# Two masked attention layers: when v is weighed and copied, how its first groups are cut, and where one exponential stands

## The edit

The second and third groups of head 0's tiles become 4 and 9 tiles (they were 6 and 7). v of heads 2 and 3 is weighed at masks 26 and 44 (they were 30 and 46), and head 2's low part is taken at mask 36 (it was 35). Each of the four copies of a high part waits for one more pair of masks than the copy before it (before, the copies went two by two). The exponential of the last half's second group stands ahead of the last two of the eight normalisations of the tiles before it.

```diff
-        FIRST = (slice(0, 3), slice(3, 9), slice(9, NT))
+        FIRST = (slice(0, 3), slice(3, 7), slice(7, NT))
...
-        WEIGHED_AT, LOW_AT = (3, 30, 46), (17, 35, 53)
+        WEIGHED_AT, LOW_AT = (3, 26, 44), (17, 36, 53)
...
             for t in range(HALF):
+                if t == HALF - 2:
+                    grow(WHOLE + 1)
                 normalise(t, 0)
             for g in range(1, len(GROUPS)):
-                grow(WHOLE + g)
+                if g > 1:
+                    grow(WHOLE + g)
                 for t in range(HALF + GROUPS[g - 1].start, HALF + GROUPS[g - 1].stop):
                     normalise(t, g)
...
                     if h == 1:
-                        pool.wait_ge(far_mask_full, (WEIGHED_AT[0] + 1) // 2 + piece // 2)
+                        pool.wait_ge(far_mask_full, (WEIGHED_AT[0] + 1) // 2 + piece)
                     else:
-                        pool.wait_ge(mask_full, (WEIGHED_AT[h - 1] + 1 - NT) // 2 + piece // 2)
+                        pool.wait_ge(mask_full, (WEIGHED_AT[h - 1] + 1 - NT) // 2 + piece)
```

## The program it belongs to

```python
q = (h @ W).reshape(B, N, H, D)          # N = 2048, H = 4, D = 64
e = e_src[:, :, None, :] + e_dst[:, None, :, :]
e = jnp.where(e >= 0, e, ALPHA * e)
e = jnp.where(mask, e, NEG_INF)
attn = jax.nn.softmax(e, axis=2)
h_prime = jnp.einsum('bijh,bjhd->bihd', attn, q)
x = _layernorm(x + jax.nn.elu(h_prime.reshape(B, N, H * D)))
```

## Baseline

| | before |
|---|---|
| median of 3 runs | 391.87 us (391.8 to 393.31) |
| the profiled execution's own time | 390.79 us |
| its span (slowest core, core 6) | 389.0 us |
| spans of the 8 cores | 385.4 to 389.0 us |
| mean granted TensorE clock, 8 cores | 0.988 to 0.995 |
| TensorE matmul busy | 365.8 us (94%) |
| VectorE busy | 321.0 us (83%) |
| ScalarE busy | 309.6 us (80%) |
| GpSimd busy | 40.8 us (10%) |

### Its profile

The page is one execution under the profiler, slowest core; times in us unless marked ns, Lnnn a source line. Parts: engine busy times, 40 slices in busy tenths (PEclk is TensorE's granted clock), DMA queues, the critical chain, the costliest instruction groups (busy, mean ns, idle before and its releaser), DMA issues.

```text
span 389.0 us, 14039 instructions; the slowest of 8 cores (385.4 to 389.0 us)
## 1 busy us (share of the span) xinstructions
PE 365.8 (94%) x6103; PEld 301.8 (78%) x6103; DVE 321.0 (83%) x641; ACT 309.6 (80%) x440; POOL 40.8 (10%) x59
## 2 busy tenths in 40 slices
PE   7899878999999999999999989799999899999991
PEld 7676564777678667776786678698999899999991
DVE  1679839787886897888878987899999999699784
ACT  2666674688578666887897897899999999979994
POOL 0300100010111010101110111111001101100021
PEclk9999999999999999999999999999999999999996
DMA  7979998599697795697996645135302501400015
GB/s 206 302 143 281 207 250 211 168 242 187 163 272 192 142 264 165 177 282 169 259 203 118 176 83 111 53 99 85 72 17 58 114 3 17 46 5 3 5 49 173
DMA packets 49016, 56.16 MB, mean 144 GB/s; under 512 B 35949, under 2 KB 38202, under 8 KB 48570
## 3 DMA queue, kind: packets, MB, share of 16 engines
q1 hardware_dynamic: 48378, 53.66, 55.7%
q0 software_dynamic: 576, 1.60, 3.5%
HBM read 43.12 MB, written 2.14 MB: 116 GB/s over the span
## 4 chain that ended last, share of the span: by engine, by line
PE 71%; DVE 6%; issue 5%; ACT 4%; DMA 2%; POOL 1%; SPq 1%; POOLq 0%; DVEq 0%
PE acc L1227 28%; PE e_ps L399 16%; PE out_ps L453 6%; PE out_ps L445 6%; PE out_ps L446 6%; PE pT_ps L431 3%; PE x_ps L474 2%; DMA adj_in<-adj 2%; PE y_ps L382 2%; PE x_ps L464 1%; ACT x_all L1360 1%; PE acc L1231 1%; SPq L258 1%; ACT probs L603 1%; DVE probs L805 1%
## 5 line engine op out<-in xcount | busy, mean ns | idle before, releaser
L1227 PE MATMUL acc<-v,masks 128*128 128x65 f16 x4096 | 129.2, 193 | 3.7 <-issue 2.4
L1227 PEld LDWEIGHTS acc<-v,masks 128*128 128x128 fp8e4 x4096 | 128.3, 97 | 4.7 <-issue 2.8
L1326 ACT ACTIVATE masks<-probs,d_huge 128x2048 fp8e4<-128x2048 f32 (+1 forms) x60 | 102.3, 1791 | 0.0
L445 PE MATMUL out_ps<-h_hi,pT_hi 128*128 128x257 f16 x256 | 59.8, 274 | 0.9 <-ACT gat L619 0.9
L446 PE MATMUL out_ps<-h_lo,pT_hi 128*128 128x256 f16 x256 | 59.5, 273 | 0.0
L399 PE MATMUL e_ps<-xT_hi,y_hi 128*128 128x512 f16 x128 | 48.5, 379 | 1.0 <-DVE bankmax L780 0.9
L399 PE MATMUL e_ps<-xT_hi,y_lo 128*128 128x512 f16 x128 | 48.5, 379 | 0.0
L399 PE MATMUL e_ps<-xT_lo,y_hi 128*128 128x512 f16 x128 | 48.5, 379 | 0.0
L611 ACT ACTIVATE pT_hi<-pT_ps 128x512 f16<-128x512 f16 x64 | 38.0, 593 | 7.3 <-PE pT_ps L431 7.2
L780 DVE CUSTOM_DVE_ANT_0 probs<-e_ps,edge_bias 128x512 f32<-128x512 f32 x64 | 43.4, 681 | 0.1
L1453 DVE SCALAR_TENSOR_TENSOR masks<-masks,adjT 128x1024 int32<-128x1024 int32 (+1 forms) x40 | 40.2, 1006 | 1.8 <-ACT masks L1326 1.7
(11 more groups left out here) (156 smaller groups left out, 542.8 us busy)
## 6 DMA issues: line engine op xcount, KB each, us to landing
adj_in<-adj SPq DMA_DIRECT2D x32, 512.0 KB, 5.2
adjT_in<-adj_turned SPq DMA_DIRECT2D x32, 512.0 KB, 6.2
probs<-s_rows SPq DMA_DIRECT2D x24, 128.0 KB, 2.9
probs<-xT SPq DMA_DIRECT2D x4, 512.0 KB, 8.6
x_all<-x SPq DMA_DIRECT2D x4, 512.0 KB, 11.5
out<-x_all SPq DMA_DIRECT2D x16, 128.0 KB, 1.9
v<-values POOLq DMA_DIRECT2D x12, 130.0 KB, 3.9
q<-w SPq DMA_DIRECT2D x1, 512.0 KB, 4.8
```

Of the source, the lines that this page charges most:

```text
L445: nc.tensor.matmul(out_ps[:, 0:C + 1], w_hi, h3_hi[:, j, :], start=(j == 0), stop=False)
L1227: ins = nc.tensor.matmul(into, weights, v[:, h % 2, l, j, m], start=(first and unit == m == l == 0), stop=True, skip_group_check=True)
L1326: nc.scalar.activation(mask_bytes[:, slot(NT * h + j), 0, cols, j % 2], s_row, ACT.Relu, bias=d_huge[:, h, j:j + 1], scale=HUGE, saturate= ...
```

## Measured

The edit saved 0.84% of the run time.

The changed kernel took 389.14 us in the median (388.58 to 389.68, 4 runs) against 392.35 us (391.8 to 393.31, 4 runs) for the kernel before: ratio 0.9916, 95% interval 0.9888 to 0.9943. In a second comparison, beside more runs of the kernel before, the ratio was 0.9946 (0.9918 to 0.9973), a gain of 2.3 us where the first comparison had 3.2; the intervals overlap. Means and ratios leave out the executions in which a lower granted clock on one die made the time over 4% longer.

What follows compares the result with a forecast made beforehand. TensorE, busy nearly throughout the heads stage, then a chain of vector, scalar and GpSimd work were taken to bound the kernel. 0.95 + 0.3 + 0.8 = 2.05 us, from 391.87 to about 389.8 us, range 388.6 to 391.3.

Steps and rivals of the forecast that it cites:

- third term: In the heads stage, spreading the copies of v over four mask pairs should shorten some TensorE gaps: 0.8 us.
- The exponential ahead of two normalisations: At the end, the second group's exponential starts about 1.0 us earlier, after six normalisations instead of eight: worth 0.95 us.
- Four tiles instead of six in head 0's second group: At the start, TensorE waits 0.8 us for a low part; smaller high and low parts take 0.3 us off.
- The four gaps of 2.4 us follow the copies of v: TensorE's four "issue" gaps, 2.4 us in all, follow the copies of v and lie where DMA is busiest.
- Spreading the copies is what shortens the gaps: Spreading the copies of v over four mask pairs should shorten some of TensorE's gaps, taken as 0.8 us.
- The earlier weighing costs nothing, TensorE has 4 us to spare: Weighing v at mask 26 delays that cut to 296.8 us; TensorE needs it at about 300.6 us, so no cost.
- The slowest core gains most, since it has most gaps: Across the cores, the slowest has the most "issue" gaps on TensorE, so it gains most; no separate size given.

## Afterwards

### Why the prediction was right, and what stays unproven in its third term

The measured gain, 3.2 us and then 2.3 us in a second comparison, is about 1.0 us from the end of the kernel, 0.3 us from its first sums, and 1 us or more from shorter gaps on TensorE. The gaps come from the copies of v: with no copies at all they fell to 0.14 us a core, and with a head's four copies issued at once one core lost 5.04 us to them and the kernel became 1.1 us slower than before. In these gaps TensorE runs out of instructions: they come by DMA, 256 at a time, and the copies hold them up, as worked out below. The forecast, 389.8 us and about 2 us of gain, held; the point was 0.7 us above the 389.14 us measured. Of the 3.2 us a part is the first comparison's own: the kernel before took 392.45 us there in the mean of four runs, and 391.01 and 390.84 us in the two comparisons with 29 and 11 runs. Step by step:

- *The exponential ahead of two normalisations, 0.95 us.* Right. VectorE's idle time before the addition fell from 1.36 to 0.38 us, and the stretch from TensorE's sums of the second group to the last normalisation went from 9.38 to 8.41 us in the mean of the cores. TensorE's last sums did come just in time: VectorE took them up at 380.72 us, straight behind the second group's statistics.
- *Four tiles instead of six in head 0's second group, 0.3 us.* Right: from the first weighing to TensorE's start on that group 4.61 us became 4.34 us on every core, 0.27 us.
- *The four gaps of 2.4 us follow the copies of v.* Right, and shown by leaving the copies out and by bunching them. With only v's earlier weighing and the copies one by one the kernel took 389.80 us against 391.01 us; the 0.8 us of the forecast was a little small, 1.2 us (0.1 to 2.0 by the interval) was measured.
- *Spreading the copies is what shortens the gaps.* This step is not borne out. The forecast gave the whole 0.8 us to the spreading and none to the earlier weighing. With the copies two by two again and only the weighing early, 1.9 us of the 2.3 us stayed (1.3 us of it from the first two steps), and the gaps were 0.81 us a core against 0.71 and 0.98 us in two profiles of the full change. Spreading shortened the gaps behind head 1's copies from about 0.6 to 0.26 us a core. Behind head 2's copies the earlier weighing alone went with a fall from 0.67 to 0.13 us, probably because half of the copies then run ahead of the loads of the row terms of the logits, and with the spreading on top they were 0.50 us. What the spreading alone is worth in time is left open: 0.4 us, inside the uncertainty of about 0.9 us. So that the sum came out is in part luck: 0.8 us was about the size of both parts together, not shown for the one that it was given to.
- *The earlier weighing costs nothing, TensorE has 4 us to spare.* Right: the cut of masks 26 and 27 ended at 297.8 us, and TensorE waited for no mask there.
- *The slowest core gains most, since it has most gaps.* Right in direction. Over all runs of the second comparison the mean core span fell by 1.7 us (386.71 to 385.01) and the mean of the slowest core by 2.3 us (389.01 to 386.72).

What TensorE lacks in a gap can be worked out, though no row names it. In the profile of the changed kernel TensorE has 6103 matmuls and 6103 weight loads, and the row of the instruction queue moves its bytes in 48 packets:

```profile
PE 366.6 (95%) x6103; PEld 302.1 (78%) x6103; DVE 321.3 (83%) x641; ACT 309.5 (80%) x440; POOL 40.8 (11%) x59
...
q8 instruction: 48, 0.79, 0.9%
```

If these packets carry TensorE's instructions alone, that is 12206 / 48 = 254 instructions and 16.5 KB a packet, 65 bytes an instruction; and neighbouring gaps lie one packet apart, as in the kernel before on core 6:

```profile
268.22 4.03 PE L1227 MATMUL acc<-v,masks 128*128 128x65 f16 x128 [0.75 <-issue]
272.50 7.67 PE L1227 MATMUL acc<-v,masks 128*128 128x65 f16 x244 [0.25 <-issue]
```

128 matmuls and 128 weight loads are 256 instructions. The spacing holds throughout: between 248 and 313 us the eight profiled executions, eight cores each, have 44 pairs of successive gaps on a core, and 38 of them lie a whole multiple of 128 matmuls apart. The other six are 126 matmuls, each from a gap at 261.5 to 264.3 us to the next at 267.2 to 269.4 us.

The start times of the instruction queue's packets say the rest. Each is 16,384 bytes long, and they start 3.8 to 3.9 us apart in the median of each profile. In all 113 gaps between 248 and 372 us of these executions TensorE resumes 1.2 to 1.9 us after such a packet has landed; at a time chosen at random that would be so about once in six. On core 6 of the kernel with a head's four copies at once, packets start at 320.98, 324.73, 331.36 and 335.26 us: the third is 6.6 us behind the second, and it starts when the last packets of the copies end (331.37 us). TensorE resumes at 333.62 us, behind its gap of 1.17 us. The DMA queues of that core from 325.7 to 331.3 us, and then from 331.3 to 333.7 us (queue: packets, MB, share of the 16 engines' time):

```profile
q0 software_dynamic: 191, 0.53, 76.3%
```

```profile
q8 instruction: 1, 0.02, 2.5%
q0 software_dynamic: 1, 0.00, 0.1%
```

On core 6 of the kernel without copies, a packet of the instruction queue starts within that first stretch, at 327.69 us. The core's two other gaps (1.85 and 2.02 us) follow instruction packets that start 6.6 and 6.0 us behind the one before. So the gaps are TensorE's own next instructions arriving late, and the copies are what makes the costly ones late: without copies five gaps of 0.21 to 0.25 us are left on the eight cores. DMA engines need not be busy in the gap itself: from 332 to 334 us their share there is 0.00.

The DMA engines' load ahead of the gaps at 303.9 and 308.6 us in the kernel before, by stretch (busy us of PE, PEld, DVE, ACT and POOL behind the stretch's length, clock, DMA share, GB/s):

```profile
300.00:302.00 2.00, 2.00 (x73) 2.00 (x70) 2.00 (x3) 2.00 (x2) 0.70 (x2) 1.00 0.87 157
302.00:304.00 2.00, 1.91 (x64) 1.79 (x60) 2.00 (x3) 2.00 (x2) 0.66 (x2) 1.00 1.01 172
304.00:306.00 2.00, 1.45 (x48) 1.45 (x49) 2.00 (x3) 2.00 (x2) 0.00 (x0) 1.00 0.79 122
```

and for the changed kernel in the same stretch:

```profile
300.00:302.00 2.00, 2.00 (x72) 2.00 (x69) 2.00 (x3) 2.00 (x2) 0.49 (x1) 1.00 0.61 115
302.00:304.00 2.00, 1.49 (x50) 1.37 (x47) 2.00 (x3) 2.00 (x2) 0.49 (x1) 1.00 0.79 162
```

The share went from 0.87 and 1.01 to 0.61 and 0.79, and yet this core's two gaps here hardly shrank, from 1.41 to 1.27 us in sum: the mean load is a weak sign, the time of the instruction packet a strong one. The granted clock is 1.00 in both, so the gaps are no matter of the clock. The Trainium skill, "DMA: Bandwidth & Descriptors", section "Queues, rings and completion order", says that each DMA engine takes turns between the queues it has work for, a whole packet at a time; an instruction packet would then wait for a packet of the copies. The trace agrees that it waits, but not that one such turn is all: the packet at 331.36 us came about 2.8 us later than at the usual distance, and a packet of the copies took 0.36 us in the mean and 0.9 us at most. What makes up the rest is not shown. The Trainium skill, "Perfetto Trace Analysis", section "The 4-stage abstract model", has instructions of 64 bytes, which agrees with the 65 bytes above.

Open stays why the gaps differ so much from core to core in one execution, and whether spreading the copies is worth anything.

### What to carry to other kernels

A gap of an engine that waits for nothing in the profile can be the engine's own instructions coming late: count the instructions between neighbouring gaps, compare them with the bytes per packet of the instruction queue, and look when that queue's packets started. In a kernel with long unrolled matmul streams, do not issue in a bunch bulk DMAs that nobody is in a hurry for: with a head's four copies at once the kernel was 1.1 us slower than the kernel before, although it kept 1.3 us of gains elsewhere. Whether one by one is better than two by two these runs do not resolve. And where one engine makes many small steps in a row, look whether something that another engine idles for can go ahead of the last few of them: here 1.0 us for an exponential moved ahead of two normalisations.

### What the runs showed of the hardware

- TensorE's instructions arrive during the run, in DMA packets of 16,384 bytes, 256 instructions each by the distances of the gaps. Usually 3.8 to 3.9 us apart, they came up to 6.6 us apart behind copies, and TensorE resumed 1.2 to 1.9 us after one had landed.
- DMA traffic whose data TensorE is not waiting for slows it: four copies of 130 KB issued at once were followed by a gap of 1.2 to 2.0 us, three times over on one core; without copies the largest gap was 0.25 us on any core.
- The cost is spread unevenly: with the four copies at once one core of eight lost 5.0 us and another 0.2 us, in the same execution of the same program. A kernel timed by its slowest core pays the largest.
- A casting copy of 130 KB took 3.1 to 5.0 us to land two by two (median 3.9, core 6 of the kernel before) and 3.0 to 4.6 us one by one (median 3.3, core 6 of the changed kernel).
